# Two layer norms of a transformer's first layer: the normalisation of rows moved from VectorE to GpSimd

### What is the reference?

```python
def _layernorm(x, axis=-1, eps=1e-05):
    m = jnp.mean(x, axis=axis, keepdims=True)
    v = jnp.var(x, axis=axis, keepdims=True)
    return (x - m) / jnp.sqrt(v + eps)
...
    x = L0_attn_x                                    # (8, 256, 256) float32
    xn = _layernorm(x, axis=-1)                      # the first norm
    x = x + _L0_attn_ref(xn, ...) + _L0_ffn_ref(xn, ...)
    xn = _layernorm(x, axis=-1)                      # the second norm
    x = x + _L1_attn_ref(xn, ...) + _L1_ffn_ref(xn, ...)
```

### What does the change do?

GpSimd gets the function `normalise` and runs it right behind the inverse root: for the first norm of turns 1 to 3 (three turns of four tiles) and for the second norm of all four turns (sixteen tiles). VectorE's two places for it go. The first norm of turn 0 stays on VectorE. On GpSimd the rows stand where the root stood, in steps 11 and 12 for the first norm and one step after the output projection for the second, ahead of the step's low halves and of its weight preparation. `tiles_of` only moves out to where both engines see it.

```diff
@@ gpsimd
+        def normalise(n, at, xs, outs, done):
+
+            pool.wait_ge(rstd_ok, n)
+            for t, (x, out) in enumerate(zip(xs, outs)):
+                pool.tensor_scalar(out, x, mv[:, at + t, 0:1], rstd[:, at + t:at + t + 1], ALU.subtract, ALU.mult).then_inc(done, 1)
+
...
             if g in ln_stats_at:
-                inverse_root(ln_stats_at[g][1] * TP // 2, TP // 2)
-            for kind, _, i in late[g - 1] if g else ():
+                half = slice(ln_stats_at[g][1] * TP // 2, (ln_stats_at[g][1] + 1) * TP // 2)
+                inverse_root(half.start, TP // 2)
+                normalise(roots[0], half.start, tiles_of(x_in[:, ln_stats_at[g][0] % 2])[half], tiles_of(xn)[half], ln_done)
+            for kind, q, i in late[g - 1] if g else ():
                 if kind == "out":
                     inverse_root(stats_of(i), 1)
+                    if i == 0:
+                        pool.wait_ge(xn1_out.sem, xn1_out.at(q, 0))
+                    normalise(roots[0], stats_of(i), [x1[q % 2][:, i, :]], [xn1[:, i, :]], norm1_ok.sem)
             if g in ctx_high_at:
                 context_low(*ctx_high_at[g])
             lows(early[g])
@@ vector, step
-            if g in xn1_at:
-                p, i = xn1_at[g]
-                if i == 0:
-                    dve.wait_ge(xn1_out.sem, xn1_out.at(p, 0))
-                normalise(stats_of(i), [x1[p % 2][:, i, :]], [xn1[:, i, :]], norm1_ok.sem)
-            if g in ln_at:
-                p, half = ln_at[g]
-                own_half = slice(half * TP // 2, (half + 1) * TP // 2)
-                normalise(half * TP // 2, tiles_of(x_in[:, p % 2])[own_half], tiles_of(xn)[own_half], ln_done)
             for item in early[g]:
                 early_item(item)
```

More of the change, by code:

```diff
@@ L417, in sync, with tiles_of @@
         return store_normed, store_logits, store_sum
+    def tiles_of(t):
+        return [t[:, i, :] for i in range(TP)]
     def gpsimd(pool):
@@ L653, in normalise @@
                 dve.tensor_scalar(out, x, mv[:, at + t, 0:1], rstd[:, at + t:at + t + 1], ALU.subtract, ALU.mult).then_inc(done, 1)
-        def tiles_of(t):
-            return [t[:, i, :] for i in range(TP)]
         def low_of(item, dst, src, high, bias=None):
```

### What did one profiled run look like?

The page is one execution under the profiler, slowest core; times in us unless marked ns, Lnnn a source line. Parts: engine busy times, 40 slices in busy tenths (PEclk is TensorE's granted clock), DMA queues, the critical chain, the costliest instruction groups (busy, mean ns, idle before and its releaser), DMA issues.

```text
span 1111.8 us, 21342 instructions
## 1 busy us (share of the span) xinstructions
PE 1046.6 (94%) x7339; PEld 956.7 (86%) x7339; DVE 840.2 (76%) x1696; ACT 687.6 (62%) x1922; POOL 519.5 (47%) x626
## 2 busy tenths in 40 slices
PE   8768899899899799999999999999999999999997
PEld 6657779779778688888899999999999999899997
DVE  6676787887867667887777777778777777777776
ACT  3856676766665435555666666766666665555554
POOL 5586665664675000007844454444453443588200
PEclk9999999999999999999999999999999999999999
DMA  7746746746664296624544554445445453333130
GB/s 219 230 129 193 215 142 204 202 153 190 176 211 138 91 261 175 220 87 157 173 139 139 150 203 148 149 134 158 161 140 177 147 163 99 106 100 97 65 114 19
DMA packets 140490, 171.71 MB, mean 154 GB/s; under 512 B 11232, under 2 KB 103520, under 8 KB 139488
## 3 DMA queue, kind: packets, MB, share of 16 engines
q1 hardware_dynamic: 137312, 161.96, 47.7%
q0 software_dynamic: 3072, 8.39, 2.3%
HBM read 121.95 MB, written 48.37 MB: 153 GB/s over the span
## 4 chain that ended last, share of the span: by engine, by line
PE 64%; DVE 13%; POOL 8%; ACT 6%; DMA 4%; issue 3%; SPq 2%; DVEq 0%; POOLq 0%; ACTq 0%
PE ps_m L1703 25%; PE ps_s L1703 9%; PE ps_t L1703 7%; PE ps_b L1703 4%; PE ps_b L849 3%; POOL d_xs L1332 3%; ACT probs L502 2%; PE ps_t L1858 2%; PE ps_c L1858 2%; PE ps_c L1703 2%; DMA d_w_head<-parts 2%; DVE neg_max L791 2%; PE ps_t L916 1%; PE ps_m L849 1%; DMA d_q_scr<-sT 1%
## 5 line engine op out<-in xcount | busy, mean ns | idle before, releaser
L1450 ACT ACTIVATE probs_a<-ps_s,neg_max_a 128x256 f32<-128x256 f32 x256 | 118.0, 473 | 139.6 <-DVE neg_max_a L1667 139.6
L1703 PE MATMUL ps_m<-xTa,w_qk 128*128 128x512 f32 x768 | 199.0, 398 | 4.2 <-DVE v L1519 1.6
L1703 PEld LDWEIGHTS ps_m<-xTa,w_qk 128*128 128x128 f32 x768 | 136.8, 188 | 34.7 <-issue 5.4
L502 ACT ACTIVATE probs<-ps_s,neg_max 128x128 f32<-128x128 f32 (+1 forms) x256 | 104.9, 422 | 55.4 <-DVE neg_max L791 54.2
L1667 DVE TENSOR_REDUCE neg_max_a<-ps_s 128x2 f32<-128x512 f32 x128 | 87.9, 690 | 43.3 <-PE ps_s L1703 41.7
L1349 POOL CAST we_down<-raw_down_e 128x256 fp32r<-128x256 f32 x47 | 18.7, 398 | 208.5 <-DMA raw_down_e<-in_we_down 208.5
L1703 PE MATMUL ps_m<-w_v,xTa 128*128 128x256 f32 x768 | 106.1, 288 | 0.0
L1703 PE MATMUL ps_s<-kTa,qTa 128*128 128x256 f32 x768 | 102.9, 283 | 0.3 <-DVE kTa L1489 0.2
L1703 PE MATMUL ps_t<-pTa,v 128*128 128x256 f32 x762 | 102.8, 284 | 0.0
L1703 PEld LDWEIGHTS ps_s<-kTa,qTa 128*128 128x128 f32 x768 | 96.7, 192 | 1.0 <-DVE kTa L1489 0.7
L1703 PEld LDWEIGHTS ps_t<-pTa,v 128*128 128x128 f32 x762 | 96.2, 191 | 0.1
(11 more groups left out here) (261 smaller groups left out, 2827.9 us busy)
## 6 DMA issues: line engine op xcount, KB each, us to landing
w_qk<-d_w_head SPq DMA_DIRECT2D x64, 512.0 KB, 3.9
raw_up<-in_we_up SPq DMA_DIRECT2D x47, 352.0 KB, 3.6
d_w_head<-parts SPq DMA_DIRECT2D x128, 128.0 KB, 2.6
raw_down_e<-in_we_down SPq DMA_DIRECT2D x47, 256.0 KB, 2.9
codes<-in_w_codes SPq DMA_DIRECT2D x64, 128.0 KB
scales<-in_w_scales SPq DMA_DIRECT2D x64, 128.0 KB
q<-d_q_scr SPq DMA_DIRECT2D x28, 256.0 KB, 5.3
d_xs<-zeros SPq DMA_DIRECT2D x16, 384.0 KB, 5.6
```

Of the source, the lines that this page charges most:

```text
L502: last = act.activation(probs[:, g % 3, a * w:(a + 1) * w], ps_s[g % 2][:, a * w:(a + 1) * w], ACT.Exp, bias=neg_max[:, g % 2, a:a + 1], s ...
L1450: last = act.activation(probs[:, s, t, :], ps_s[s][:, t * SEQ:(t + 1) * SEQ], ACT.Exp, bias=neg_max[:, s, t:t + 1], scale=1.0, accum_out=s ...
L1703: last = pe.matmul(out, lhs[i], rhs[j], start=start and n == 0, stop=stop and n == 2, skip_group_check=True)
```

### What were the times without the change?

| | |
|---|---|
| time, median of 3 runs | 1114.16 us (1112.99 to 1114.19) |
| profiled execution | span 1111.8 us, 21342 instructions |
| TensorE (PE) busy | 1046.6 us, 94% |
| VectorE (DVE) busy | 840.2 us, 76% |
| ScalarE (ACT) busy | 687.6 us, 62% |
| GpSimd (POOL) busy | 519.5 us, 47% |
| chain that ended last | PE 64%, DVE 13%, POOL 8%, ACT 6%, DMA 4%, issue 3%, SPq 2% |

### Faster or slower?

New time over old: 1.0062, so slower.

The kernel with the change takes 1120.62 us in the median of four runs (1118.71 to 1123.12), the kernel before 1114.0 us beside it. The ratio is 1.0062, with a 95% interval of 1.005 to 1.0074: some 7 us slower, where 1112.5 us was forecast. The profiled execution is the longest of the four (1123.12 us, span 1121.4 us); two of the others took 1118.7 us.

The account below looks back on a forecast made before the run. In the first 385 us no engine binds alone; waits pass between TensorE, ScalarE, VectorE and GpSimd. The sum -5.3 + 3.4 = about -1.9 us gave 1112.5 us, range 1108.5 to 1117.5.

Parts of the forecast that it names:

- 3.4 us lost: Turn 0: four GpSimd normalisations at 0.85 us each ahead of the last low half, nearly all visible.
- That GpSimd is the chain in turn 0: Up to 70 us GpSimd itself is the chain: two inverse roots, then the FFN hidden tile's last low half.
- The price of a row on GpSimd: All 28 moved 128x256 normalisations: 0.85 us each, from the nearest single-input operation there; 24 us on GpSimd in all.
- the place between the roots and the low half: Turn 0: four normalisations enter GpSimd's queue before the subtraction that the first output projection needs, costing 3.4 us.
- The gain of 5.3 us: First 385 us: normalisations on the chain, 0.65 us at 77.7 us, 1.6 us in turn 1, later two turns alike.
- That GpSimd's results come early enough to hide its slowness: Moved normalisations: results come a step or two before TensorE asks, so the slower engine is mostly unseen; no separate size.
- strongest way to be slower: Only 2 us gained and GpSimd's longer queue delays its subtractions: about 1119 us; slower by over 0.2% had chance 0.23.
- Its first part: VectorE's freed slots were filled by waits anyway, so only 2 us are gained.
- Its second part: GpSimd's longer queue also holds up its subtractions in turns 1 and 2, by some 1.7 us each.

### Why was the prediction wrong?

The forecast was a small gain, 5.3 us saved against 3.4 us lost; the kernel became 0.62% slower. The main cause is four of the 28 rows: those of the first norm that GpSimd makes in turn 0, while it is already busy nearly without a gap. Put on GpSimd alone, with all others left on VectorE, they gave a ratio of 1.005; with only them put back on VectorE, 1.0024 was left. The second cause, by the medians, is one single row, the last of the second norm: with it put back as well, the ratio was 0.9997 (0.9987 to 1.0006).

- **That GpSimd is the chain in turn 0, and that four rows there show nearly in full: right.** GpSimd's subtraction for the last hidden tile, its low half, which TensorE needs for the first output projection, began 4.9 us later, and TensorE's wait for it grew from 1.8 to 6.9 us.
- **The price of a row on GpSimd, estimated at 0.85 us: too low.** It is 1.225 us, three times VectorE's 0.41 us. The operation that served as measure multiplies by a constant; a normalisation subtracts and multiplies with two scalars per partition. The four rows cost 4.9 us, not 3.4 us. The Trainium skill, GPSIMD Engine Reference, section "Engine selection", has operations of one input run at roughly line rate on GpSimd; the trace does not agree, with 1.225 us against 0.41 us.
- **That the loss hangs on the place between the roots and the low half: incomplete.** With the four rows moved behind the low half the kernel stayed at 1.0062. GpSimd's lateness then reached TensorE through the next things that it hands on: a row of the second norm (1.8 us of waiting, which moved its transposes by only 0.4 us) and above all, by way of weight chunks in SyncE's queue, the queries of turn 1 (a stop of 3.58 us). With SyncE's store of these queries moved ahead of one weight chunk as well, the stop fell to 0.55 us, and the ratio was still 1.0053.
- **The gain of 5.3 us: wrong, the largest error of the sum.** It counted the normalisations on the chain at their full length. With 23 rows on GpSimd and the five harmful ones on VectorE, VectorE had 23 x 0.41 = 9.4 us less to do, and the time changed by a ratio of 0.9997. Single traces lie on either side: the last variance of the second norm came at 384.61 us in the kernel before, at 381.80 us with the four rows of turn 0 back, and at 385.74 us with the last row back too. A likely reason is that a chain names the instruction that ended last, and with it gone another engine's hand-over of nearly the same time ends last; no run isolates this.
- **That GpSimd's results come early enough to hide its slowness: wrong for the last row.** Ahead of it is only the chain of sum, variance and root. From variance to transpose it takes 2.18 in place of 1.29 us, and the twelve matmuls behind it took 2.49 in place of 1.44 us, at half clock, in the trace of the change.
- **Left out: what TensorE's clock does behind a longer wait.** In the profiled run after the change the granted clock is 0.54 from 70 to 80 us, where it was 0.83, and 0.91 from 100 to 110 us and from 380 to 400 us, where it was 1.00. The Trainium skill, TensorE: Matmul & The Clock Gate, section "HAM oscillation — how this bites in real kernels", tells of waits for data that put the clock back to half; the trace agrees, with the 6.9 us wait and the half-speed matmuls behind it. The longer half speed behind that wait is about 1.1 us (5.9 in place of 4.8 us), as the kernel before had a stretch of it there too. One run with the four rows alone on GpSimd had a mean clock of 0.997, as the kernel before, and took 1118.1 us: the wait itself is the greater part. How much the clock adds in the median was not isolated.

Taken out of the change one after the other, the four rows were 0.38% (1.0062 to 1.0024), or about 4 us, and the last row 0.27%, about 3 us, with next to nothing back; the four rows alone gave 0.5%, 5.6 us. The forecast's strongest way to be slower named about the right time, 1119 us. Its first part held, as the freed slots gave nothing in the median. Its second part, GpSimd's low halves held up in turns 1 and 2, did not: from 100 to 290 us neither trace has a wait of TensorE for a hidden tile's low half. That its time came out near was luck.

### What carries over to other kernels?

Look at the receiving engine's busy share in the stretch where the moved work lands, not over the whole span: GpSimd was at 47% over the span, but 93% busy from 42 to 70 us (26.05 of 28 us), and there 4.9 us of added work lengthened the kernel by about as much. Move work only where the receiver waits: 23 of 28 rows could go at no cost in the median, and five made the loss. GpSimd, which feeds several others in order, passed its lateness on through more than one of them, transfers in SyncE's queue among them, so reordering one hand-over only shifted the stop.

### What did the runs show of the hardware?

A GpSimd operation of one input with two scalars per partition took 1.225 us for 128x256 float32 elements, and one with a constant 0.854 us; the same normalisation took 0.41 us on VectorE. TensorE ran twelve matmuls of 128x256 in 2.56 us behind a wait of 1.8 us, and in 1.44 us at full clock. Its half-speed stretches differed from run to run of one kernel: the four runs of the changed kernel had mean clocks of 0.989, 0.992, 0.994 and 0.994 and took 1123.12, 1122.52, 1118.73 and 1118.71 us.
